# A two-layer decoder on eight cores: the first attention centres its scores on TensorE and turns x and the weight pieces by DMA

### What is the reference?

```python
xq = rope((x @ Wq).reshape(32, 64, 32, 16)); xk = rope((x @ Wk).reshape(32, 64, 8, 16)); xv = (x @ Wv).reshape(32, 64, 8, 16)
scores = einsum(q, repeated k) * 16 ** -0.5, masked above the diagonal
x = layernorm(x + softmax(scores) @ v @ Wo)
...
def block_qdq_weight(w, block=32, bits=4):          # gate, up and down of layer 0
    wb = w.reshape(out_f, in_f // block, block)
    scale = maximum(max(abs(wb), axis=-1) / 7, 1e-12)
    return clip(round(wb / scale), -8, 7) * scale
```

### Which lines change?

Three things change in the first attention.

- The maxima are written negated as bfloat16, and TensorE adds them to the scores in PSUM, with four matmuls of an identity by 512 broadcast columns in the middle of the output projection. The exponentials read PSUM, and the scores' place is held until they are done. VectorE's subtraction is gone.
- The halves of x are made in SBUF from the rows as loaded, and one DMA transpose puts them in place (tiles 2 to 16; tile 1 goes through TensorE as before). The halves of the eight weight pieces are made in SBUF likewise, and two DMA transposes for each piece put them in place. TensorE no longer turns either, and ScalarE's copy of a piece out of PSUM is gone. There are two copies of the turned x.
- The rounding of a piece is one instruction on VectorE in place of two, without the two clips; this also holds for the seven pieces of the cross attention that follows.

```diff
         flat = self.rnd[0:r, n % 2, 0:width]
         dve.wait_ge(self.nat_used, n + 1)
-        self.nc.vector.tensor_scalar(flat, flat, MAGIC, MAGIC + 7.0, ALU.add, ALU.min).then_inc(self.step, 1)
-        dve.wait_ge(self.step, n * self.STEPS + 5)
-        self.nc.vector.tensor_scalar(flat, flat, MAGIC - 8.0, MAGIC, ALU.max, ALU.subtract).then_inc(self.step, 1)
+        self.nc.vector.tensor_scalar(flat, flat, MAGIC, MAGIC, ALU.add, ALU.subtract).then_inc(self.step, 1)
     def scaled(self, pool, n):
         r, width = self.shape(n)
...
+class BlockPiecesByTransfer(BlockPieces):
...
+        self.nc.vector.tensor_tensor(self.blocks(self.rnd, n), self.blocks(self.nat, n),
+                                     self.over_blocks(self.inv[0:r, 0:width // self.BLK], n), ALU.mult).then_inc(self.nat_used, 1)
+    def half(self, n, e):
+        r, width = self.shape(n)
+        return self.halves[0:r, n % 2, e, 0:width]
+    def high(self, act, n):
+        act.wait_ge(self.rounded, n + 1)
+        if n >= 2:
+            act.wait_ge(self.sent[n % 2], 32 * (n // 2))
+        r, width = self.shape(n)
+        self.nc.scalar.copy(self.half(n, 0), self.rnd[0:r, n % 2, 0:width]).then_inc(self.high_kept, 1)
+    def low(self, pool, n):
+        pool.wait_ge(self.high_kept, n + 1)
+        r, width = self.shape(n)
+        self.nc.gpsimd.tensor_tensor(self.half(n, 1), self.rnd[0:r, n % 2, 0:width], self.half(n, 0), ALU.subtract).then_inc(self.low_kept, 1)
+    def all_sent(self, b):
+        return 32 * len(range(b, len(self.turns), 2))
+    def send(self, sp, n):
+        m = self.first + n
+        r, width = self.shape(n)
+        sp.wait_ge(self.low_kept, n + 1)
+        for e in range(2):
+            sp.dma_start_transpose(self.weights.wgu[:, e, :, :, m * P:m * P + r].rearrange("p m c r -> p (m c) r"), self.half(n, e)
+                                   ).then_inc(self.sent[n % 2], 16)
...
         TURNS = range(-2, NT + 2)
-        USES = (("o", -1), ("x", 3), ("q", 2), ("k", 2), ("y", -1))
+        USES = (("o", -1), ("q", 2), ("k", 2), ("y", -1))
...
+                def transposed(turn):
+                    sp.wait_ge(x_low_ready, turn)
+                    if turn > 2:
+                        sp.wait_ge(qkv_ready, turn - 2)
+                    sp.dma_start_transpose(xT(turn).rearrange("p m c n -> p (m c) n"), xh[:, :, :].rearrange("p m n -> p (m n)")
+                                           ).then_inc(x_sent[turn % 2], 16)
...
                         norm.store(sp, x_mid, turn - XR - 1, turn - XR)
+                    if turn > 2:
+                        transposed(turn)
+                    if blocks.at(turn - 7) is not None:
+                        blocks.send(sp, blocks.at(turn - 7))
...
                     mm.then_inc(xt_turned, 1)
                 def project(turn):
-                    pe.wait_ge(xT_ready, turn)
+                    if turn == 1:
+                        pe.wait_ge(x_low_ready, 1)
+                    else:
+                        pe.wait_ge(x_sent[turn % 2], 16 * (turn // 2))
...
                     pe.wait_ge(qT_ready, turn)
                     if turn > 1:
-                        pe.wait_ge(centred, turn - 1)
+                        pe.wait_ge(exp_ready, turn - 1)
                     if turn > 2:
                         pe.wait_ge(pT_ready, turn - 2)
...
+                def centre(turn):
+                    pe.wait_ge(mx_ready, turn)
+                    for j in range(4):
+                        mm = pe.matmul(ps_s[:, j, :, :, :].rearrange("p a e k -> p (a e) k"), ident16[:, :],
+                                       minus_mx[:, 8 * j:8 * j + 8].unsqueeze(2).broadcast_to([P, 2 * DC, S]), start=False, stop=True, skip_group_check=True)
+                    mm.then_inc(centred, 1)
                 def turn_probs(turn):
                     pe.wait_ge(probs_ready, turn)
...
+                    pe.wait_ge(exp_ready, min(turn + 1, NT))
                     for j in range(4):
                         for a in range(DC):
                             h = 8 * j + 2 * a
...
                                                tile_position=(0, 32 * j))
                     mm.then_inc(o_ready, 1)
-                def output(turn):
+                def output(turn, part=None):
                     if turn == 1:
                         pe.wait_ge(w_ready, 4)
...
                     pe.wait_ge(oT_ready, turn)
                     wait_for_bank(pe, "y", turn)
                     for c, m, n in products:
+                        if part and (c, m, n) == products[6]:
+                            centre(part)
                         mm = pe.matmul(bank("y", turn).rearrange("p c n -> p (c n)"), oT[:, m, c, :], w_all[:, n, c, NW:],
                                        start=(c, m, n) == products[0], stop=(c, m, n) == products[-1])
                     mm.then_inc(proj_ready, 1)
...
                     elif real(t - 1):
                         turn_probs(t - 1)
-                    if split_piece(t) is not None:
-                        if real(t):
-                            pe.wait_ge(centred, t)
-                        if real(t - 1):
-                            pe.wait_ge(pT_ready, t - 1)
-                        blocks.turn(pe, split_piece(t), place(), ident)
                     if real(t - 1):
                         attend(t - 1)
-                    if real(t + 3) and t + 3 > 1:
-                        turn_x(t + 3)
                     if real(t + 1):
-                        if split_piece(t) is not None:
...
                         project_q(t - NT + 2)
                         project_k(t - NT + 2)
                     if real(t - 1):
-                        output(t - 1)
+                        output(t - 1, t + 1 if real(t + 1) else None)
+                    elif real(t + 1):
+                        centre(t + 1)
...
             def _(act):
                 def x_part(turn):
-                    act.wait_ge(xt_turned, turn)
-                    if turn > 1:
-                        act.wait_ge(qkv_ready, turn - 1)
-                    split_high(nc, xT[:, 0, :, :], bank("x", turn)).then_inc(x_high, 1)
+                    if turn == 1:
+                        act.wait_ge(xt_turned, 1)
+                        split_high(nc, xT(1)[:, 0, :, :], bank("x", 1)).then_inc(x_high, 1)
+                    else:
+                        act.wait_ge(xt_in[turn % XR], 16 * ((turn + XR - 1) // XR))
+                        if turn > 2:
+                            act.wait_ge(x_sent[(turn - 1) % 2], 16 * ((turn - 1) // 2))
+                        split_high(nc, xh[:, 0, :], xt[:, turn % XR, :]).then_inc(x_high, 1)
...
                     if turn > 2:
                         act.wait_ge(probs_turned, turn - 2)
-                    nc.scalar.activation(pr[:, turn % 2, :, :], sc[:, :, :], ACT.Exp, scale=HD ** -0.5).then_inc(exp_ready, 1)
+                    nc.scalar.activation(pr[:, turn % 2, :, :], ps_s[:, :, :, :, :].rearrange("p j a e k -> p (j a e) k"), ACT.Exp, scale=HD ** -0.5
+                                         ).then_inc(exp_ready, 1)
...
                     if t == 0:
                         out_weights_high()
-                    if split_piece(t) is not None:
-                        act.wait_ge(blocks.whole_kept, split_piece(t) + 1)
-                        blocks.high(act, split_piece(t))
+                    if prepared(t - 2) is not None:
...
                 def x_low(turn):
                     dve.wait_ge(x_high, turn)
-                    split_low(nc, xT[:, 1, :, :], bank("x", turn), xT[:, 0, :, :]).then_inc(xT_ready, 1)
+                    if turn == 1:
+                        split_low(nc, xT(1)[:, 1, :, :], bank("x", 1), xT(1)[:, 0, :, :]).then_inc(x_low_ready, 1)
+                    else:
+                        split_low(nc, xh[:, 1, :], xt[:, turn % XR, :], xh[:, 0, :]).then_inc(x_low_ready, 1)
...
                 def softmax_a(turn):
                     dve.wait_ge(scores_ready, turn)
                     scores = ps_s[:, :, :, :, :].rearrange("p j a e k -> p (j a e) k")
-                    nc.vector.tensor_reduce(mx[:, :], scores, AX.X, ALU.max).then_inc(mx_ready, 1)
-                    dve.wait_ge(mx_ready, turn)
-                    if turn > 1:
-                        dve.wait_ge(exp_ready, turn - 1)
-                    nc.vector.tensor_tensor(sc[:, :, :], scores, mx[:, :].unsqueeze(2).broadcast_to([P, NH, S]),
-                                            ALU.subtract).then_inc(centred, 1)
+                    nc.vector.tensor_reduce(minus_mx[:, :], scores, AX.X, ALU.max, negate=True).then_inc(mx_ready, 1)
                 def softmax_b(turn):
                     dve.wait_ge(exp_ready, turn)
...
                     if prepared(t - 1) is not None:
                         blocks.scaled(pool, prepared(t - 1))
-                    if split_piece(t - 1) is not None:
-                        blocks.low(pool, split_piece(t - 1))
```

(74 more changed lines are left out.)

### Where does the old version spend its time?

The page is one execution under the profiler, slowest core; times in us unless marked ns, Lnnn a source line. Parts: engine busy times, 40 slices in busy tenths (PEclk is TensorE's granted clock), DMA queues, the critical chain, the costliest instruction groups (busy, mean ns, idle before and its releaser), DMA issues. The chain is left out here.

```text
span 1297.4 us, 34332 instructions; the slowest of 8 cores (1273.4 to 1297.4 us)
## 1 busy us (share of the span) xinstructions
PE 1071.7 (83%) x14970; PEld 677.4 (52%) x14970; DVE 989.5 (76%) x1465; ACT 655.7 (51%) x964; POOL 381.7 (29%) x301
## 2 busy tenths in 40 slices
PE   5789999988999889993899999976628997956577
PEld 3456666655666666662444444434415665624464
DVE  3998888846788788875776479989973696979764
ACT  2555555565565566542222279879932553423221
POOL 1465555532324433442000022214620011114420
PEclk9898888888889899876799999996758997977589
DMA  6111111130122211101210033262428368411100
GB/s 150 50 51 50 51 50 34 49 101 19 48 74 67 74 58 44 37 19 50 58 41 9 1 106 96 93 185 97 154 58 240 101 200 224 136 27 53 53 11 17
DMA packets 55441, 98.50 MB, mean 76 GB/s; under 512 B 14492, under 2 KB 17660, under 8 KB 53916
## 3 DMA queue, kind: packets, MB, share of 16 engines
q1 hardware_dynamic: 55292, 96.31, 25.3%
HBM read 75.58 MB, written 20.71 MB: 74 GB/s over the span
## 5 line engine op out<-in xcount | busy, mean ns | idle before, releaser
L1836 PE MATMUL f0g_ps_w<-f0x_xqT,f0u_wgu 128*128 128x512 f16 (+1 forms) x1056 | 233.3, 381 | 6.1 <-ACT f0g_up L1898 4.7
L1836 PEld LDWEIGHTS f0g_ps_w<-f0x_xqT,f0u_wgu 128*128 128x128 f16 (+1 forms) x1056 | 105.6, 101 | 129.1 <-ACT f0g_up L1898 7.7
L1457 POOL TENSOR_TENSOR a_pr<-a_pr,a_cross_rs 128x1024 f32<-128x1024 f32 x32 | 60.5, 1910 | 152.2 <-DVE a_cross_rs L1322 152.2
L2115 POOL TENSOR_SCALAR f_inner<-f0g_gate_count,f0g_gate_par 128x512 f32<-128x512 uint16 (+1 forms) x44 | 33.7, 767 | 216.0 <-ACT f0g_gate_count L1888 216.0
L1154 ACT ACTIVATE a_pr<-a_sc 128x1024 f32<-128x1024 f32 x32 | 33.8, 1058 | 108.2 <-DVE a_sc L1312 108.0
L941 PEld LDWEIGHTS a_ps_s<-a_kp,a_full 32*64 32x64 f32 x4096 | 73.6, 148 | 26.4 <-issue 26.2
L941 PE MATMUL a_ps_s<-a_kp,a_full 32*64 32x32 f32 x4096 | 78.6, 231 | 8.6 <-issue 8.6
L825 PE MATMUL a_ps_qkv<-a_w_all,f0w_wd 128*128 128x256 f16 (+1 forms) x384 | 79.6, 368 | 7.1 <-DVE f0w_wd L57 7.1
L1308 DVE TENSOR_REDUCE a_cross_mx<-a_ps_s 128x32 f32<-128x1024 f32 x32 | 39.1, 1222 | 45.7 <-PE a_ps_s L941 45.6
L1877 ACT ACTIVATE f_inner<-f0g_ps_w 128x512 f32<-128x512 f32 (+1 forms) x44 | 26.2, 597 | 90.9 <-PE f0g_ps_w L1836 90.9
L2001 DVE TENSOR_REDUCE f0g_gate_ends<-f_inner 128x1 f32<-128x512 f32 (+1 forms) x44 | 30.1, 684 | 46.0 <-ACT f_inner L1877 45.8
(11 more groups left out here) (338 smaller groups left out, 2688.1 us busy)
## 6 DMA issues: line engine op xcount, KB each, us to landing
up_scratch<-f0g_up SPq DMA_DIRECT2D x40, 256.0 KB, 2.8
f0x_xqT<-up_scratch SPq DMA_DIRECT2D x10, 1024.0 KB, 4.8
x_after<-a_xn SPq DMA_DIRECT2D x32, 256.0 KB, 2.2
h_stage<-in_latent_q SPq DMA_DIRECT2D x8, 1024.0 KB, 9.0
h_stage<-in_latent_o SPq DMA_DIRECT2D x8, 1024.0 KB, 8.5
a_xt<-in_x SPq DMA_DIRECT2D x16, 256.0 KB, 3.5
a_xt<-x_after SPq DMA_DIRECT2D x16, 256.0 KB, 2.8
f0u_xg<-x_after SPq DMA_DIRECT2D x16, 256.0 KB, 2.9
```

Of the source, the lines that this page charges most:

```text
L1457: nc.gpsimd.tensor_tensor(part, part, cross.per_row(cross.rs, g).unsqueeze(2).broadcast_to([P, 2 * cross.SLOTS, cross.SPAN]), ALU.mult).th ...
L1836: mm = pe.matmul(ps_w[0:r, bank, :], wgu[:, a, m, c, it * P:it * P + r], xqT[:, g, b, c, :], start=(c, a, b) == products[0], stop=(c, a, b ...
```

### What were the times without the change?

| | before |
|---|---|
| median of 3 runs | 1298.52 us (1293.37 to 1374.95) |
| span of the profiled execution, slowest core | 1297.4 us |
| PE busy | 1071.7 us (83%) |
| DVE busy | 989.5 us (76%) |
| ACT busy | 655.7 us (51%) |
| POOL busy | 381.7 us (29%) |
| first attention: first and last subtraction of the maxima start at | 34.2 and 268.0 us |
| the two rounding instructions for a piece (DVE, 8 pieces of this stage) | 6.2 us each in all, 694 ns for one |
| loads of a tile of x from HBM, 256 KB, issue to landing | 3.5 us |
| stores of a normalised tile, 256 KB | 2.2 us |

### Did it help?

Change in run time: +2.9%.

The changed kernel takes 1333.22 us (median of 4 runs, 1329.9 to 1344.16) against 1295.94 us for the kernel before beside it. The ratio is 1.0287, 95% interval 1.0221 to 1.0354: the change makes it slower. All ratios here leave out the executions in which the cores of one die ran longer at a lower clock, so a ratio need not be the quotient of two medians.

The account below looks back on a forecast made before the run. TensorE was taken to bound most of the first attention, VectorE only its early stretch. 5 us counted from TensorE's net and about 3 us from the early stretch made 8 us less: 1290 us, between 1270 and 1322 us.

Parts of the forecast that it names:

- the transpose's free time: First attention, DMA transpose of x: low half ready at 140.09, next projection starts at 144.74, so 4.65 us are free.
- The way to the slower side: DMA transpose of x needing 8 to 9 us: some 14 iterations wait about 4 us each, about 1345 us; slower chance 0.17.
- TensorE's net of some 9 us less: First attention: turning x (11 us) and pieces (14.5 us) leaves TensorE, added matmuls cost 16.5 us; 5 us of it counted.
- its centring: First attention: four added 512-column TensorE matmuls a tile, about 1.0 us a tile and 16.5 us in all.
- The gain of about 8 us: Whole kernel: 5 us from TensorE's net plus about 3 us in the early stretch where VectorE leads, giving 1290 us.
- The exponentials: First attention: exponentials now holding the scores' place are covered by half the output projection and the first projections behind them.

### Why was the prediction wrong?

The main cause of the 2.9% is the order in which one engine's program issues the transfers. The transpose of x stood behind the load of the next weight piece, and that load waits until VectorE has divided an earlier piece. In a typical such iteration the transpose left 6.4 us after its data were ready, and TensorE stood still for 6.04 us and then worked at a granted clock of 0.52 for 5.6 us; six iterations of the stage have such a wait, of 3.9 to 6.4 us. With the transpose moved ahead of the load, and nothing else, the kernel took 1293.52 us, 0.9942 of the kernel before (0.9903 to 0.9982). With the order kept and the load put one turn later, so that its waits for the division fell from 84.5 to 5.0 us, it took 1280.51 us, 0.9876 (0.9778 to 0.9973). It is the load's wait that held the transpose, and only to a small part its 512 KB: in the changed kernel a transpose behind a load landed in 3.7 to 4.5 us and one without a load ahead in 3.0 to 3.4 us (one in 4.8), about 1 us of difference against the 6.4 us of the late issue. The first maxima of the next stage start 29 to 40 us later on every core, and what follows takes as long as before.

- **The step that failed** is the one on the transpose's free time: I took 4.65 us, from the low half of x being ready to the next projection, as time that the transpose has for itself, and asked only how long it takes from issue to landing. The free time was well read (4.43 us in the changed kernel, 113.73 to 118.16), and the landing in 3.5 us, median, fits into it; even the 4.2 us of a transpose behind a load would. But the transpose was not issued when its data were ready. It was issued 6.4 us later in an iteration that loads a piece. The diff shows this order, and the kernel before already had the six loads waiting for the division, 89.4 us in all by the waits of its queue.
- **The way to the slower side** was named, through the right instruction, but as a slow transfer of 8 to 9 us in each of 14 iterations, at a chance of 0.17. The transfer was fast. The late issue hit six iterations, and five of them became some 8 to 9 us longer.
- **TensorE's net of some 9 us less** was composed of right sizes: its centring was put at 16.5 us and took 18.3 us in the changed kernel, and 17.3 us with the centring alone on the kernel before. Its use was not borne out: TensorE was taken for the bound of the stage from one core. That core had a granted clock of 0.81 and 30.99 us of 32 busy; another core in the same execution had 1.00 and 28.27 us. The centring alone, on the kernel before, should have cost time by that step and brought some: 1292.33 us, 0.9931 (0.9883 to 0.9979). In that run no core had 0.81 in this stretch, so for the slower clock the step stays open.
- **The gain of about 8 us** was near what the change has in it with the transpose issued first: 0.58% of 1302.31 us, the kernel before beside it, is 7.6 us. The agreement is luck in part: the sum counted the centring as a cost on TensorE, and by itself it is a gain. The transfers with VectorE still subtracting, and the transpose issued first, took 1292.77 us, 0.9910 (0.9874 to 0.9945).
- **The slow matmuls behind a wait** were in no term. They are 2.7 of the 8.9 us that a late iteration loses.
- **The first transpose** was not counted either. For the second tile nothing covers it: it is issued at 23.44 us and TensorE's projection starts at 26.65 us, where before it started at 23.40 us. The first maxima start at 36.49 us instead of 32.24, and at 36.86 us in the kernel with the transpose of x issued ahead of the load, which does not mend this.
- **The exponentials** in the scores' place were covered, as forecast: the turning of the probabilities waited 1.9 us for them in the whole stage.

### What carries over to other kernels?

When a transfer is put on the path of the next stage, read the program of the queue that issues it: everything ahead of it in that order, and what each of those instructions waits for, belongs to its latency as much as its landing time. Issue first what a busy engine waits for, or give what stands ahead a turn more, so that it waits for nothing. Before calling an engine the bound, look at the same stretch on several cores and at the granted clock of each: 97% busy at 0.81 and 88% busy at 1.00 were the same program in the same execution.

### What did the runs show of the hardware?

The division of a piece (two inputs in SBUF) took 1.21 us in all eight cases of the kernel before and a median of 2.85 us in the changed one, on core 0. In the kernel before it started behind the subtraction, when GpSimd's normalisation of the probabilities (3.62 us) was over. Now it starts at 130.07 us, inside the normalisation from 128.22 to 131.84 us, and ends at 132.92 us, 1.08 us after it. With the centring alone on the kernel before the median is 2.61 us, and the division again ends 1.08 us after the normalisation (139.50 against 138.42 us). With the transfers and VectorE subtracting it is 1.22 us. So it goes with the missing subtraction, without which the division starts inside the normalisation, and not with the transfers. The Trainium skill's page "SBUF — State Buffer", section "Who interferes with whom", says that a VectorE instruction with two SBUF inputs contends with a GpSimd instruction that reads SBUF, over ports that one of them holds at a time; the trace agrees. Of the 6.4 us by which the transpose leaves late, 1.6 us are this. VectorE's gain from the missing subtraction was in part given back at this place: 21.6 us for eight divisions, against 9.7 us before.
